# Two-layer attention: first queries of a causal group, its first maxima, and the output product

## The diff under test

The queries of units 0 to 2 are copied from QHc and QLc within SBUF instead of from q_d. Each key chunk has a semaphore of its own, and a unit's first maximum waits for the chunks up to its own. Sixteen items, one behind each of the first 16 value tiles, stand ahead of the scores, where there were 24 between banks; the other eight go beside the steps, and the last value bank of two tiles goes behind the scores of step 0. The output product splits Wo and yT into a high and a low part and makes three passes in float32r. The bias of the product moves from VectorE to ScalarE, and the six additions of a tile in layer 0 become one.

```diff
-    items = [i for u in range(2, UNITS1) for i in causal_items(u)]
+    items = [i for u in range(UNITS1) for i in causal_items(u)][NAHEAD1:]
...
+NAHEAD1 = 16
 BESIDE1 = causal_beside()
-AHEAD1 = causal_items(0) + causal_items(1)
+AHEAD1 = (causal_items(0) + causal_items(1))[:NAHEAD1]
...
                             sp.dma_start(KB[0:D1, j, :, cols].bitcast(F32), src.to_broadcast([D1, 2, CH]))\
-                                .then_inc(c_kb, 16)
-                        if c:
-
-                            hold(sp, c_qd, (b * G1 + g) * (2 * NCH * 16) + 32 * c)
+                                .then_inc(c_kb[c], 16)
+                        hold(sp, s_lo, gi * (2 * NCH) + 2 * (c + 1))
                         for u in range(QSLOTS):
-                            if CAUSAL_UNITS[u][1] == c - 1:
+                            if CAUSAL_UNITS[u][1] == c:
                                 if u < 2:
-                                    max_queries(u)
-                                score_queries(u)
-                        hold(sp, s_lo, gi * (2 * NCH) + 2 * (c + 1))
+                                    first_max_queries(u)
+                                first_score_queries(u)
...
+            def first_max_queries(u):
+
+                (j, c), slot = CAUSAL_UNITS[u], u % 2
+                src = QHc[D1 * j:D1 * j + D1, c * CH:(c + 1) * CH].bitcast(F32).rearrange("p (o n) -> p o n", o=1)
+                sp.dma_start(QM[0:D1, slot].bitcast(F32), src.to_broadcast([D1, NG1, CH])).then_inc(c_qm[slot], 16)
+
+            def first_score_queries(u):
+
+                (j, c), slot = CAUSAL_UNITS[u], u % QSLOTS
+                r, cols = slice(D1 * j, D1 * j + D1), slice(c * CH, (c + 1) * CH)
+                for i in range(2):
+                    sp.dma_start(QA[D1 * i:D1 * i + D1, slot].bitcast(F32), QHc[r, cols].bitcast(F32))\
+                        .then_inc(c_qs[slot], 16)
+                src = QLc[r, cols].bitcast(F32).rearrange("p (o n) -> p o n", o=1)
+                sp.dma_start(QB[0:D1, slot].bitcast(F32), src.to_broadcast([D1, NG1, CH])).then_inc(c_qs[slot], 16)
+
...
-                        pe.wait_ge(c_kb, gi * (NCH * H1 * 16) + NCH * H1 * 16)
+                        for x in range(max([y for _, y in CAUSAL_UNITS[:u]], default=-1) + 1, c + 1):
+                            pe.wait_ge(c_kb[x], (gi + 1) * (H1 * 16))
...
-                for n in range(NV):
-                    values(v, n)
-                    if n == 0:
-
-                        pe.wait_ge(s_lo, (v + 1) * (2 * NCH))
-                        pe.wait_ge(s_one, b * (3 * G0 + G1) + 3 * G0 + g + 1)
-                    for it in beside_values(AHEAD1, n):
-                        item(*it)
-
-                pe.wait_ge(s_pe, v * NV + NV)
+                for n in range(NV - 1):
+                    for i in range(V_BANKS[n][1]):
+                        value_tile("causal", v, n, i)
+                        for it in ahead_causal(V_BANKS[n][0] + i):
+                            item(*it)
+
+                pe.wait_ge(s_lo, (v + 1) * (2 * NCH))
+                pe.wait_ge(s_one, b * (3 * G0 + G1) + 3 * G0 + g + 1)
                 for n in range(NSTEP + 2):
+                    if n == 1:
+
+                        pe.wait_ge(s_pe, v * NV + NV - 1)
                     if n < NSTEP:
                         scores(n)
+                    if n == 0:
+                        values("causal", v, NV - 1)
...
-                            pe.wait_ge(s_oy, n0 * 3 + (n - 1))
+                            pe.wait_ge(s_ol, n0 * 3 + (n - 1))
...
-                pe.wait_ge(s_oy, n0 * 3 + 3 * (c + 1))
+                pe.wait_ge(s_ol, n0 * 3 + 3 * (c + 1))
                 for m in range(KC):
                     n = c * KC + m
+                    if c == 0:
+                        pe.wait_ge(s_wl, (b * 2 + layer) * KC + (m + 1))
                     if n >= 4:
                         pe.wait_ge(s_oa, n0 * KC + (CREDIT + n - 3))
+                    bank = SC[:, (n % 4) * 512:(n % 4) * 512 + CH]
                     for k in range(KC):
-                        last = mm(SC[:, (n % 4) * 512:(n % 4) * 512 + CH], Wo[:, k, m * P:(m + 1) * P],
-                                  yT[:, c % 2, k, :], start=(k == 0), stop=(k == KC - 1))
+                        w = slice(m * P, (m + 1) * P)
+                        mm(bank, WoH[:, k, w], yH[:, c % 2, k, :], start=(k == 0), stop=False)
+                        mm(bank, WoH[:, k, w], yL[:, c % 2, k, :], start=False, stop=False)
+                        last = mm(bank, WoL[:, k, w], yH[:, c % 2, k, :], start=False, stop=(k == KC - 1))
...
+                    if c == 0:
+                        act.wait_ge(s_wo, b * 32 + 16 * (layer + 1))
+                        for m in range(KC):
+                            w = slice(m * P, (m + 1) * P)
+                            nc.scalar.activation(WoH[:, :, w], Wo[:, :, w], ACT.Copy).then_inc(s_wh, 1)
+                    for m in range(KC if c and layer == 0 else 0):
+
+                        n = (c - 1) * KC + m
+                        act.wait_ge(s_or[n % 2], n0 * KC * 8 + 16 * (n // 2 + 1))
+                        nc.scalar.activation(res[:, n % 2, :], res[:, n % 2, :], ACT.Identity,
+                                             bias=bproj[:, m:m + 1]).then_inc(s_ob, 1)
...
+                def lows(c):
+
+                    for t in range(3):
+                        n = 3 * c + t
+                        dve.wait_ge(s_oy, n0 // KC * 3 + (n + 1))
+                        src = TP[:, n % 2, :].rearrange("p (k n) -> p k n", k=KC)
+                        part = slice(t * P, (t + 1) * P)
+                        hi, lo = yH[:, c % 2, :, part], yL[:, c % 2, :, part]
+                        if layer:
+                            nc.vector.tensor_tensor(lo, src, hi.bitcast(F32), ALU.subtract).then_inc(s_ol, 1)
+                            continue
+                        for k in range(KC):
+                            l_, s_, h_ = lo[:, k, :], src[:, k, :], hi[:, k, :]
+                            if k < G0:
+                                l_, h_ = (y[:, c % 2, k, :].rearrange("p (r w c) -> p w r c", w=CW, c=QW)[:, t]
+                                          for y in (yL, yH))
+                                s_ = s_.rearrange("p (r c) -> p r c", c=QW)
+                            ins = nc.vector.scalar_tensor_tensor(
+                                out=l_, in0=s_, scalar=bqkv[:, k, 2:3], in1=h_.bitcast(F32),
+                                op0=ALU.add, op1=ALU.subtract)
+                        ins.then_inc(s_ol, 1)
+
...
+                lows(0)
+                for m in range(KC):
+                    w = slice(m * P, (m + 1) * P)
+                    dve.wait_ge(s_wh, (b * 2 + layer) * KC + (m + 1))
+                    nc.vector.tensor_tensor(WoL[:, :, w], Wo[:, :, w], WoH[:, :, w].bitcast(F32), ALU.subtract)\
+                        .then_inc(s_wl, 1)
+                for c in range(1, NCH + 1):
+                    if c < NCH:
+                        lows(c)
+                    tiles(c - 1)
```

More of the change, by code:

```diff
@@ L192, in causal_beside @@
 def causal_beside():
-    items = [i for u in range(2, UNITS1) for i in causal_items(u)]
-    due = {STEP_AT[u, 0] - 1: sum(len(causal_items(v)) for v in range(2, u + 1)) for u in range(2, UNITS1)}
-    out, done, step = [[] for _ in range(NSTEP + 3)], 0, 1
+    items = [i for u in range(UNITS1) for i in causal_items(u)][NAHEAD1:]
+    due = {STEP_AT[u, 0] - 1: sum(len(causal_items(v)) for v in range(u + 1)) - NAHEAD1 for u in range(1, UNITS1)}
+    out, done, step = [[] for _ in range(NSTEP + 3)], 0, 0
     while done < len(items):
@@ L301, in build @@
                      ("QM", [P, 2, NG1, CH], F32R), ("V1", [P, NT, H1, 2 * V1W], F32R)],
-                    [("yT", [P, 2, KC, CH], F32), ("res", [P, 2, CH], F32), ("xs", [P, NT, C], F32),
-                     ("sk", [P, 4, T], F32R), ("gt", [P, 8, RUNP], F32)])
+                    [("xs0", [P, NT, C], F32), ("sk", [P, 4, T], F32R), ("gt", [P, 8, RUNP], F32)],
+                    [("xs1", [P, NT, C], F32), ("yH", [P, 2, KC, CH], F32R), ("yL", [P, 2, KC, CH], F32R),
+                     ("res", [P, 2, CH], F32), ("WoH", [P, KC, C], F32R), ("WoL", [P, KC, C], F32R)])
         QH, QL, KH, KL, KST, QS = o["QH"], o["QL"], o["KH"], o["KL"], o["KST"], o["QS"]
@@ L309, in build @@
         PHI1, PLO1 = (x[:, :].rearrange("p (s n) -> p s n", s=3) for x in (QHc, QLc))
-        yT, res, xs, sk, gt = o["yT"], o["res"], o["xs"], o["sk"], o["gt"]
+        xs, sk, gt = [o["xs0"], o["xs1"]], o["sk"], o["gt"]
+        yH, yL, res, WoH, WoL = o["yH"], o["yL"], o["res"], o["WoH"], o["WoL"]
         YF = YT[:, :, :].rearrange("p t c -> p (t c)")
@@ L434, in build @@
         c_lp = sem("c_lp")
-        c_kb = sem("c_kb")
+        c_kb = [sem(f"c_kb{i}") for i in range(NCH)]
         c_qm = [sem(f"c_qm{i}") for i in range(2)]
@@ L448, in build @@
         s_oy = sem("s_oy")
+        s_ol = sem("s_ol")
```

(90 more changed lines are left out.)

## The computation

```python
q, k, v = heads(xf @ Wq), heads(xf @ Wk), heads(xf @ Wv)      # 8 heads of 64, L = 2304
att = einsum('bhqd,bhkd->bhqk', q, k) / sqrt(hd) + bias_t + bias_p
att = where(causal, att, -inf)
y = softmax(att) @ v
x = x + y.transpose(0, 2, 1, 3).reshape(B, L, C) @ Wo
```

## Baseline

| | |
|---|---|
| median of 3 runs | 4686.11 us (4680.96 to 4688.45) |
| profiled execution: time, span | 4679.08 us, 4676.4 us |
| TensorE (PE) busy | 4261.2 us, 91% |
| ScalarE (ACT) busy | 2695.8 us, 58% |
| VectorE (DVE) busy | 2609.9 us, 56% |
| GpSimd (POOL) busy | 2608.4 us, 56% |
| mean granted TensorE clock | 0.958 |
| share of TensorE in the chain that ended last | 74% |

### Profiler output for the unedited kernel

One profiled execution on the slowest core, in us unless ns is written; L12 is line 12 of the kernel. 1 busy time (PEld: TensorE's weight loads), 2 busy tenths in 40 slices (PEclk: granted clock), 3 DMA queues, 4 the chain that ended last, 5 costly groups with the idle time before them and its releaser, 6 DMA issues.

```text
span 4676.4 us, 67611 instructions
## 1 busy us (share of the span) xinstructions
PE 4261.2 (91%) x22736; PEld 3241.6 (69%) x22736; DVE 2609.9 (56%) x6441; ACT 2695.8 (58%) x4575; POOL 2608.4 (56%) x2751
## 2 busy tenths in 40 slices
PE   5999999999987989889979999999999788989899
PEld 3877666666656777767659866666666476768686
DVE  3655777477554554545345657765775454646363
ACT  2755888578713545545336758875876154536372
POOL 1432888488804655646313438884886064738291
PEclk7999999999998989999989999999999899999999
DMA  5340000000042233232342400000000423232322
GB/s 189 75 100 15 18 18 9 18 18 18 9 119 86 80 86 90 72 105 57 107 148 58 90 18 18 19 6 19 19 17 28 133 69 103 57 102 63 103 62 95
DMA packets 188057, 294.21 MB, mean 63 GB/s; under 512 B 22660, under 2 KB 161890, under 8 KB 182314
## 3 DMA queue, kind: packets, MB, share of 16 engines
q1 hardware_dynamic: 185362, 285.17, 22.3%
q10 hardware_dynamic: 2352, 4.72, 0.3%
HBM read 163.41 MB, written 56.53 MB: 47 GB/s over the span
## 4 chain that ended last, share of the span: by engine, by line
PE 74%; DVE 8%; ACT 5%; POOL 5%; issue 3%; DMA 2%; SPq 2%; POOLq 0%; DVEq 0%; ACTq 0%
PE SC L852 38%; PE TP L852 18%; PE OV L852 13%; POOL QS L1778 4%; PE TP L962 3%; DVE YT L1571 2%; DVE cmax L1622 2%; ACT Pb L1323 2%; DVE cmax L1577 2%; ACT PHI L1328 2%; DMA q_d<-QLc 1%; PE TP L1175 1%; DVE un L1566 0%; PE TP L1098 0%; PE SC L1098 0%
## 5 line engine op out<-in xcount | busy, mean ns | idle before, releaser
L1778 POOL TENSOR_TENSOR QS<-Pb,PHI 128x384 fp32r<-128x384 f32 x1344 | 1318.8, 1011 | 413.0 <-ACT PHI L1328 412.0
L1791 POOL TENSOR_TENSOR QLc<-Pb,QHc 128x384 fp32r<-128x384 f32 x1008 | 998.5, 1016 | 761.2 <-ACT QHc L1359 745.8
L1323 ACT ACTIVATE Pb<-SC 128x768 f32<-128x768 f32 x864 | 701.5, 812 | 313.7 <-PE SC L852 302.4
L1357 ACT ACTIVATE Pb<-SC 128x768 f32<-128x768 f32 (+1 forms) x528 | 414.1, 784 | 352.5 <-PE SC L852 351.5
L1328 ACT ACTIVATE PHI<-SC 128x768 fp32r<-128x768 f32 (+1 forms) x864 | 573.7, 664 | 0.0
L1577 DVE TENSOR_REDUCE cmax<-SC 128x1 f32<-128x512 f32 x732 | 459.5, 628 | 115.7 <-PE SC L852 115.4
L852 PE MATMUL SC<-XN,Wg 128*128 128x384 f32 x1536 | 503.6, 490 | 17.3 <-SPq L470 16.3
L1577 DVE TENSOR_REDUCE cmax<-TP 128x1 f32<-128x512 f32 x708 | 449.5, 635 | 110.3 <-PE TP L852 110.0
L852 PE MATMUL SC<-QS,KST 128*128 128x384 f32 x1728 | 506.7, 374 | 1.7 <-issue 1.7
L852 PE MATMUL SC<-KST,QS 96*128 96x512 f32 (+3 forms) x1020 | 432.6, 428 | 42.9 <-DVE cmax L1577 27.2
L852 PEld LDWEIGHTS SC<-XN,Wg 128*128 128x128 f32 x1536 | 292.7, 191 | 220.5 <-issue 23.0
(11 more groups left out here) (165 smaller groups left out, 8197.3 us busy)
## 6 DMA issues: line engine op xcount, KB each, us to landing
QM<-q_d SPq DMA_DIRECT2D x96, 288.0 KB, 3.8
QB<-q_d SPq DMA_DIRECT2D x96, 288.0 KB, 3.7
res<-res_d SPq DMA_DIRECT2D x96, 192.0 KB, 2.4
KB<-KA SPq DMA_DIRECT2D x96, 192.0 KB, 3.9
QA<-q_d SPq DMA_DIRECT2D x192, 96.0 KB, 2.6
KST<-KH SPq DMA_DIRECT2D x48, 288.0 KB, 4.2
QB<-anx_d SPq DMA_DIRECT2D x96, 144.0 KB, 5.6
Wg<-in_wgrp SPq DMA_DIRECT2D x17, 768.0 KB, 4.2
```

The costliest lines, as they stand in the source:

```text
L1323: nc.scalar.activation(dst.rearrange("p (k n) -> p k n", k=2), ST[:, n % 2, :, 0:CH], ACT.Exp).then_inc(f_ex, 1)
L1357: nc.scalar.activation(Pb[:, o:o + w * CH].rearrange("p (k n) -> p k n", k=w), ST[:, n % 2, 0:w, 0:CH], ACT.Exp).then_inc(c_ex, 1)
L1778: nc.gpsimd.tensor_tensor(PLO[:, n % 3, k * CH:(k + 1) * CH], Pb[:, o:o + CH], PHI[:, n % 3, k * CH:(k + 1) * CH].bitcast(F32), ALU.subtract)\
L1791: nc.gpsimd.tensor_tensor(PLO1[:, n % 3, k * CH:(k + 1) * CH], Pb[:, o:o + CH], PHI1[:, n % 3, k * CH:(k + 1) * CH].bitcast(F32), ALU.subt ...
```

## A guess before measuring

TensorE was taken to set the pace where the change acts, except at the head of each of eight causal groups. Savings of 152 + 19 = 171 us from 4686 gave 4515 us, taken as 4520, range 4465 to 4585.

## Timing with the edit

The kernel now needs 4.2% less time.

The changed kernel takes 4490.95 us (median of 4 runs, 4485.58 to 4493.09) against 4687.28 us for the kernel before on the same chips: a ratio of 0.9581, 95% interval 0.9565 to 0.9598, or 196 us less. The profiled execution took 4492.49 us, its span is 4490.7 us.

A forecast was written before the change was run, and what follows sets the result against it.

The forecast's parts named there:

- causal part: Eight causal groups: 23 us a group if copies land in time, counted as 19 us, 152 us in all.
- an output product of the wrong sign: Output product: 55 us less from short passes, against 24 us and 12 us of added waits, net 19 us gained.
- The head of a group: Head of each causal group: sixteen value tiles and sixteen maximum items take 20.5 us in place of 47.8.
- given back in the steps: Steps behind a causal group's head: two value tiles and eight items move there, costing about 4.5 us.
- The deduction for the queue: Causal groups: the queue still carries offsets, key copies and stores ahead, so 19 us a group is counted, not 23.
- The cause of the stop: Ahead of a group's first maximum: 95.8 us over eight groups, because queued key copies wait until queries reach DRAM.
- the spacing of short passes: Output product: passes 0.17 us apart, 48 making 8.2 us a chunk, 2.3 us less, 55 us in all.
- waits for a transpose bank: Output product: VectorE's subtraction behind ScalarE's copy releases the bank, so TensorE waits about 1 us more per chunk, 24 us.
- 12 us at the starts: Output product: splitting the weights delays each of four starts by some 3 us, 12 us in all.
- The way to slower: Causal groups and output product: crowded queue stalls items, stop stays 12 us a group, about 4710 us; slower by over 0.2%: 0.04.

## Looking back

### Why the prediction was right in its size and wrong in two of its steps

The forecast was 4520 us (4465 to 4585); the kernel took 4490.95. It is inside the range, but the sum was made of a causal part too small by a quarter (152 us for about 200) and an output product of the wrong sign (19 us gained for 9 lost). The two errors oppose each other, and that the sum came as near as it did is in part luck.

**The main cause.** The changes in the causal groups brought about 200 us: with the output product of before put back, the kernel took 4481.51 us against 4681.16 before. Three things make it up. First, a unit's maximum no longer waits for key chunks that it does not use. With that alone in the old kernel it took 4590.09 us, 91 us less; with that alone undone in the new one, 114 us more. Second, sixteen maximum items stand one by one between value tiles, where VectorE's reductions are hidden behind the next tile: with 24 of them in lumps again the kernel took 102 us more. Third, the first queries are copied within SBUF: with the way through DRAM put back, and the queue's waits for the stores, it took 41 us more. Undone one at a time from the new kernel they come to 257 us, more than 200, since each costs more with the others in place. Put on one after the other, in the order the kernels allow, they are 91 us for the split wait, 41 for the copies put on last, and some 68 for the placing between them; the 68 is the difference that is left (4590.09 to 4531.87, and 9 for the output product), not a run of its own.

**The head of a group.** The prediction reckoned 20.5 us for sixteen tiles and sixteen items in place of 47.8, with 4.5 us given back in the steps, 23 us a group. In the group that it read, the second, the traces show 18.9 us, of which 1.23 is a wait for the copies, and 4.0 us given back: 24.8 us from group to group. The mechanism held, and both sizes nearly.

**The deduction for the queue.** It then took 4 us a group off, for copies that would land late behind the rest of the queue. They do land late: TensorE waited for them 26.2 us over the span, 3.3 us a group, but 20.1 us of that in the two groups that open an image and at most 1.4 us in each of the others. So the mechanism held here too, and the total was nearly right; this term is not what made the causal part too small. That part gave 25 us a group for the 19 forecast. Without the wait for copies the head takes 18.2 us in the mean of eight groups, for 20.5 (2.3 us); the head before took 49.3 us in the mean, where the group that was read took 47.8 (1.5 us); the steps and the queue took 0.5 and 0.7 us less than was deducted. These are 5 of the 6 us; the last one is not traced.

**The cause of the stop.** The prediction put the old stop of 95.8 us down to the queue, where key copies wait until queries have gone out to DRAM. With the queries copied within SBUF and a wait for all six key chunks, the stop was 123.0 us over eight groups. With queries over DRAM and a wait for the needed chunks only, it was 11.6 us. So the step was wrong: what stopped TensorE was waiting for the last key chunk, which the first maximum does not use. In the second group that chunk is issued 44.0 us into the group before (1605.96, the start of the projection, to 1649.95) and 40.6 us into it after (1588.47 to 1629.03), so the way through DRAM accounts for some 3 us of a stop of 9 to 19. The error did no harm to the number, since both changes were made at once.

**The output product.** The prediction took the spacing of short passes, 0.17 us, from a stretch at the full clock, and so 55 us of TensorE's work saved, against 24 us of waits for a transpose bank and 12 us at the starts. The idle time came out at 37 us more (10.8 to 47.5) for the 36 forecast, but not from these two terms: the waits for a transpose bank alone grew by 37 us (10.4 to 47.4), and no wait for the split weights shows, so the agreement of the sums is luck. The saving failed: 27 us less busy (294.3 to 266.8) in place of 55. Behind a stop of 1.96 us the granted clock was 0.58 for nearly 4 us, and it was 0.84 to 0.93 over the four stretches where it had been 0.96 and 0.98. The net is 9.3 us lost (305.0 to 314.3), not 19 gained. With the transposes over four banks of PSUM, and nothing else changed, the stop between chunks went, the clock was 1.00 in three of the stretches and 0.97 in one, and the kernel took 4430.79 us, 60 us less; TensorE was busy for 236.6 us there, 58 us less than before, so the saving that was reckoned is there once the stop is not. The passes are as short as reckoned, too: 8.43 us for 48 (1292.16 to 1300.59), for 8.2 forecast, and 9.66 us from chunk to chunk (1290.93 to 1300.59), where the changed kernel takes 13.40 (1299.66 to 1313.06). The Trainium skill, Perfetto Trace Analysis, section Matmuls, asks that independent groups of matmuls rotate through different banks, so that an evacuation overlaps with the next group; the trace agrees, at 60 us. The Trainium skill's page TensorE: Matmul & The Clock Gate, section A second HAM failure mode: psum-queue depth-cycling, tells of a kernel with frequent short pauses between groups of matmuls, in which the clock swings between its two levels; the stretches at 1.00, 0.58 and 0.98 around one stop agree.

**The way to slower.** A kernel whose early items stall on their keys, with a stop kept in each group, was put at about 4710 us. Its stop does occur when all key chunks are waited for, yet that kernel took 4604.83 us, 77 us less than the kernel before on the same chip.

### What to carry to other kernels

Before a stop is put down to the transfer it waits for, ask whether the waiting instruction needs that transfer at all: a counter shared by six chunks cost 91 us here, and splitting it needed no faster transfer. When work on TensorE is made shorter, what releases its banks must be shortened or given more banks too (60 us here). A stop can cost twice, once as idle time and once by the low clock behind it, so read the granted clock behind each. Put items that wait for another engine's reduction one by one between independent tiles, not in lumps: in lumps they cost 102 us here.

### What the runs showed of the hardware that was not expected

Behind a stop of 1.96 us in the output product the granted clock was down: it was 1.00 in the stretch before and across it, and 0.58 in the 3.8 us behind it; with four transpose banks and no such stop it stayed at 1.00. The kernel before had a stop of 0.80 us in the same place (for ScalarE's copy), and a clock of 0.96 over that output product. Behind a lump of waits of 1.26, 0.38, 0.23 and 0.77 us between short products the clock was 0.67, and the value bank there took 5.36 us for 3.73. Not every stop does this: a stop of 1.23 us among the value tiles of the changed kernel left the clock at 1.00.

A copy within SBUF was not by itself quick to land: the two QM copies within SBUF took 10.1 us in the median from issue to landing in the head of the second group, the four from DRAM 3.9 us in the same head of the kernel before. The queue had stood waiting for its stores there and was issuing without a pause here, so the two figures don't compare the two ways; that comparison was not made.
